# Attention rounds joined into one stream of units, with the softmax kept in PSUM

**Trace summary.** One profiled execution on the slowest core, in us unless ns is written; L12 is line 12 of the kernel. 1 busy time (PEld: TensorE's weight loads), 2 busy tenths in 40 slices (PEclk: granted clock), 3 DMA queues, 4 the chain that ended last, 5 costly groups with the idle time before them and its releaser, 6 DMA issues. The chain is left out here.

```text
span 3621.2 us, 66862 instructions
## 1 busy us (share of the span) xinstructions
PE 3160.9 (87%) x15256; PEld 2067.3 (57%) x15264; DVE 1884.5 (52%) x5577; ACT 1280.9 (35%) x3527; POOL 1557.8 (43%) x1335
## 2 busy tenths in 40 slices
PE   3599999999999999899999999999999986888887
PEld 2355666666666666565666666666666654545544
DVE  4255555555555555455555555555555553555655
ACT  1243343344334443343333434333343331222221
POOL 7444444444444444544444445454555441010010
PEclk8799999999999999999999999999999998999999
DMA  6633333333333333543333333333333334211110
GB/s 220 222 91 106 107 107 107 106 108 106 105 105 105 105 105 105 174 151 106 105 105 105 105 105 108 105 105 105 106 107 106 105 109 135 62 40 27 44 38 12
DMA packets 416407, 378.31 MB, mean 104 GB/s; under 512 B 83459, under 2 KB 347795, under 8 KB 415156
## 3 DMA queue, kind: packets, MB, share of 16 engines
q1 hardware_dynamic: 364676, 200.64, 19.1%
q0 software_dynamic: 50640, 174.92, 15.4%
q10 hardware_dynamic: 864, 0.63, 0.1%
HBM read 341.75 MB, written 25.85 MB: 102 GB/s over the span
## 5 line engine op out<-in xcount | busy, mean ns | idle before, releaser
L418 ACT ACTIVATE p_sb<-s_sb,nmax 128x544 f32<-128x544 f32 x512 | 383.1, 748 | 1087.1 <-DVE nmax L517 1020.5
L356 PEld LDWEIGHTS ps_oT<-pT,v_sb 128*128 128x128 f32 x4096 | 532.8, 197 | 395.1 <-ACT pT L426 200.2
L356 PE MATMUL ps_oT<-pT,v_sb 128*128 128x128 f32 x4096 | 584.1, 287 | 138.4 <-ACT pT L426 98.4
L289 PE MATMUL ps_t<-wqkv,xT 128*128 128x512 f32 x1536 | 694.0, 595 | 7.1 <-DMA xT<-x1T_scratch 7.1
L183 POOL DMA_INDIRECT v_sb<-in_v_rows_w,v_row x512 | 500.2, 977 | 284.8 <-issue 127.2
L517 DVE CUSTOM_DVE_ANT_0 s_sb<-ps_s,mask,nmax_new 128x416 f32<-128x416 f32 x512 | 333.4, 651 | 303.4 <-PE ps_s L330 221.9
L330 PE MATMUL ps_s<-k_sb,qT 128*128 128x416 f32 x1024 | 458.0, 535 | 0.0
L313 PE MATMUL ps_t<-wo,oT 128*128 128x512 f32 x1024 | 450.6, 593 | 0.4 <-ACT oT L434 0.4
L289 PEld LDWEIGHTS ps_t<-wqkv,xT 128*128 128x128 f32 x1536 | 278.6, 191 | 287.7 <-issue 280.3
L198 POOL TENSOR_SCALAR ss<-ss 128x12 f32<-128x12 f32 x64 | 13.0, 203 | 973.6 <-DVE ss L495 971.1
L533 DVE TENSOR_SCALAR_CACHE_REDUCE p_sb<-p_sb,rinv 128x544 f32<-128x544 f32 x512 | 399.1, 779 | 18.0
(11 more groups left out here) (223 smaller groups left out, 4328.2 us busy)
## 6 DMA issues: line engine op xcount, KB each, us to landing
k_sb<-in_kT SPq DMA_DIRECT2D x2048, 64.0 KB
xT<-x1T_scratch POOLq DMA_DIRECT2D x32, 256.0 KB
tab<-rope_scratch POOLq DMA_DIRECT2D x32, 256.0 KB
v_sb<-in_v_rows_w,v_row POOLq DMA_INDIRECT x512
wo<-in_wo_w POOLq DMA_DIRECT2D x2, 4096.0 KB, 14.2
v_new<-v_raw SPq DMA_DIRECT2D x128, 64.0 KB
y_scratch<-y_sb SPq DMA_DIRECT2D x32, 256.0 KB
wqkv<-in_wqkv_w SPq DMA_DIRECT2D x6, 1024.0 KB, 12.8
```

Of the source, the lines that this page charges most:

```text
L289: m = e.matmul(ps_t[bank_of(t)][:, :], xT[:, k, :], wqkv[:, k, 512 * t:512 * t + 512], start=k == 0, stop=k == KC - 1)
L356: e.matmul(ps_oT[:, :], v_sb[:, b % 2, c, h * D:(h + 1) * D], pT[:, u % 2, c, :], start=c == 0, stop=False)
L418: e.activation(p_sb[:, u % 2, :], s_sb[:, u % 2, :], ACT.Exp, bias=nmax[:, u % 2:u % 2 + 1], scale=-1.0, accum_out=rsum[:, u % 2:u % 2 + 1 ...
```

**Timings so far.**

| what | value |
|---|---|
| median of 3 runs | 3618.35 us (3615.21 to 3618.89) |
| the profiled execution | 3622.93 us, span 3621.2 us |
| PE busy (matmul) | 3160.9 us, 87% |
| PEld busy (weight load) | 2067.3 us, 57% |
| DVE busy | 1884.5 us, 52% |
| ACT busy | 1280.9 us, 35% |
| POOL busy | 1557.8 us, 43% |
| window 1400.00 to 1490.70: PE busy | 82.78 us of 90.70 |
| the same window: DVE, ACT, POOL busy | 47.48, 35.38, 46.32 us |
| granted clock of TensorE in it | 0.98 |

**Task.**

```python
q = x @ Wq.T; k = x @ Wk.T; v = x @ Wv.T           # 32 query heads, 8 key heads of 128
q, k = rope(rmsnorm(q)), rope(rmsnorm(k))
kc, vc = k_cache[block_table], v_cache[block_table] # 512 cached tokens of each sequence
k_all, v_all = concat([kc, k]), concat([vc, v])     # 544 keys
scores = where(valid, q @ k_all.T * SCALE, -1e30)   # cached tokens up to seqlen, all new ones
o = softmax(scores) @ v_all
out = o @ Wo.T
...
```

**Change tried.** The round no longer has a part of its own between the units. Each slot u issues the scores two units ahead and the transposes one unit ahead, over the end of the round too, and weighs unit u; half a projection tile, a step of the output product and a tile of the query transposes stand between these. A unit's 544 scores stand in one buffer over two PSUM banks, and mask, exponential and norm read them there; mask and exponential also write there. The transposes of the new keys go to the free rest of the same buffer. The scores of the last 128 keys are made per unit, not once for four heads. Squares of the projection are written back to PSUM. Queries and outputs have two buffers each, two rounds are unrolled in a loop, and the transfers, gathers and waits are moved accordingly.

```diff
-    s_new = sb("s_new", [P, 2, HKH, KEYS2], F32)
-    s_sb = sb("s_sb", [P, 2, KEYS], F32)
+    qT = sb("qT", [P, 2, HKH, GB, REP, S], F32)
+    oT = sb("oT", [P, 2, HQH, P], F32)
+    FROM, TURNED = 512 - KEYS1, 768
+    ps_s = [pb(f"ps_s{i}", [P, 1024], F32) for i in range(2)]
+    scores = lambda u: ps_s[u % 2][:, FROM:FROM + KEYS]
+    turned_new = lambda u: ps_s[u % 2][:, TURNED:TURNED + P]
...
-    TILE_AT = [0, 1, 2, 4, 7, 14]
+    TURN_AT = {8: 0, 9: 1, 10: 2, 11: 3, 12: 4}
+    OUT_AT = {6: (0, 2), 7: (2, 4), 8: (4, 5), 9: (5, 7), 10: (7, 8), 11: (8, 10), 12: (10, 11), 13: (11, 13), 14: (13, 14), 15: (14, 16)}
+    PLACE_AT = {0: (0, 1), 4: (0, 2), 8: (0, 3), 13: (1, 0)}
...
+    def ahead(r, u, n):
+        if u + n < UNITS:
+            return r, u + n
+        return None if last(r) else (r + 1, u + n - UNITS)
...
         def _(e):   # TensorE
-            def score(r, u):
+            def score(r, u, i):
...
-                wait(e, masked, n - 1)
-                e.matmul(ps_s[u % 2][:, 0:KEYS1], qT[:, h, b, :, :].rearrange("p r s -> p (r s)"), k_sb[:, b % 2, 0:PAGES1, h, :],
-                         start=True, stop=True).then_inc(scored, 1)
+                wait(e, normed, n - 1)
+                wait(e, p_copied_v, n - 1)
+                q = qT[:, i, h, b, :, :].rearrange("p r s -> p (r s)")
+                e.matmul(ps_s[u % 2][:, FROM:512], q, k_sb[:, b % 2, 0:PAGES1, h, :], start=True, stop=True)
+                e.matmul(ps_s[u % 2][:, 512:FROM + KEYS], q, k_sb[:, b % 2, PAGES1:NPP + 1, h, :], start=True, stop=True).then_inc(scored, 1)
...
             def turn_p(r, u):
                 n = UNITS * r + u
                 e.wait_ge(normed, n + 1)
-                wait(e, p_copied_a, 2 * n)
+                wait(e, p_copied_a, n)
+                wait(e, p_copied_v, n - 1)
...
+            def body(r, i):
                 for u in range(UNITS):
+                    h0, h1 = (u, u + 1) if last(r) else OUT_AT[u] if u in OUT_AT else (0, 0)
+                    if ahead(r, u, 2) is not None:
+                        score(*ahead(r, u, 2), i if u + 2 < UNITS else 1 - i)
+                    if u < NT and not last(r):
+                        project(r + 1, u, 0, 2)
+                    if h0 < h1 and not first(r):
+                        out_product(r - 1, 1 - i, h0, h0 + 1)
+                    if u in TURN_AT and not last(r):
+                        turn_q(r + 1, TURN_AT[u])
+                    if ahead(r, u, 1) is not None:
+                        turn_p(*ahead(r, u, 1))
+                    if u < NT and not last(r):
+                        project(r + 1, u, 2, KC)
+                    if h0 + 1 < h1 and not first(r):
+                        out_product(r - 1, 1 - i, h0 + 1, h1)
                     weigh(r, u)
...
         def _(e):   # ScalarE
             def exp(r, u):
                 n = UNITS * r + u
                 e.wait_ge(masked, n + 1)
-                wait(e, p_turned, n - 1)
-                e.activation(p_sb[:, u % 2, :], s_sb[:, u % 2, :], ACT.Exp, bias=nmax[:, u % 2:u % 2 + 1], scale=-1.0,
+                e.activation(scores(u), scores(u), ACT.Exp, bias=nmax[:, u % 2:u % 2 + 1], scale=-1.0,
                              accum_out=rsum[:, u % 2:u % 2 + 1]).then_inc(exped, 1)
...
         def _(e):   # VectorE
             def mask_scores(r, u):
...
+                e.tensor_tensor_reduce(out=scores(u), in0=scores(u), in1=mask[:, b % 2, :], scale=-SCALE, scalar=3e38,
+                                       op0=ALU.add, op1=ALU.min, accum_out=nmax[:, u % 2:u % 2 + 1]).then_inc(masked, 1)
             def norm(r, u):
...
-                e.tensor_scalar(p_sb[:, u % 2, :], p_sb[:, u % 2, :], rinv[:, u % 2:u % 2 + 1], None, ALU.mult, ALU.add,
-                                accum_out=p_total[:, u % 2:u % 2 + 1]).then_inc(normed, 1)
+                wait(e, p_turned, n - 1)
+                e.tensor_scalar(p_sb[:, u % 2, :], scores(u), rinv[:, u % 2:u % 2 + 1], None, ALU.mult).then_inc(normed, 1)
...
             def body(r):
                 for u in range(UNITS):
+                    if ahead(r, u, 2) is not None:
+                        mask_scores(*ahead(r, u, 2))
+                    if 1 <= u <= NQT and not last(r):
+                        sums(r + 1, u - 1)
+                    if ahead(r, u, 2) is not None:
+                        norm(*ahead(r, u, 2))
+                    if ahead(r, u, 1) is not None:
+                        copy_pT(*ahead(r, u, 1))
+                    if ahead(r, u, 2) is not None:
+                        mask_next(*ahead(r, u, 2))
```

More of the change, by code:

```diff
@@ L31 @@
 PAGES1 = NPP + 1 - P // PSIZE
-KEYS1, KEYS2 = PAGES1 * PSIZE, P
+KEYS1 = PAGES1 * PSIZE
 ROUNDS = HALVES * GROUPS
@@ L55, in attention @@
     tmp = sb("tmp", [P, 3 * HT // 5, D // 2], F32)
-    qT = sb("qT", [P, HKH, GB, REP, S], F32)
+    qT = sb("qT", [P, 2, HKH, GB, REP, S], F32)
     kT_new = sb("kT_new", [P, HKH, P], F32)
     v_new = sb("v_new", [P, GB, HKH * D], F32)
-    mask = sb("mask", [P, GB, KEYS], BF16)
-    s_new = sb("s_new", [P, 2, HKH, KEYS2], F32)
-    nmax_new = sb("nmax_new", [P, 2], F32)
-    s_sb = sb("s_sb", [P, 2, KEYS], F32)
+    mask = sb("mask", [P, 2, KEYS], BF16)
     nmax = sb("nmax", [P, 2], F32)
@@ L69, in attention @@
     pT_new = sb("pT_new", [P, 2, P], F32)
-    oT = sb("oT", [P, HQH, P], F32)
+    oT = sb("oT", [P, 2, HQH, P], F32)
     y_sb = sb("y_sb", [P, HID], F32)
-    ps_s = [pb(f"ps_s{i}", [P, L], F32) for i in range(2)]
-    ps_new = pb("ps_new", [P, 512], F32)
+    FROM, TURNED = 512 - KEYS1, 768
+    ps_s = [pb(f"ps_s{i}", [P, 1024], F32) for i in range(2)]
     ps_pT = pb("ps_pT", [P, LC * P], F32)
-    ps_pTn = pb("ps_pTn", [P, 512], F32)
     ps_oT = pb("ps_oT", [P, P], F32)
     ps_t = [pb(f"ps_t{i}", [P, 512], F32) for i in range(2)]
-    ps_q = [ps_new, ps_s[0], ps_s[1], ps_pT, ps_pTn]
+    scores = lambda u: ps_s[u % 2][:, FROM:FROM + KEYS]
+    turned_new = lambda u: ps_s[u % 2][:, TURNED:TURNED + P]
     dma_x, dma_tab, dma_bt = (sem(n) for n in ("dma_x", "dma_tab", "dma_bt"))
-    dma_vn, v_cleared = sem("dma_vn"), sem("v_cleared")
-    new_scored, new_copied, new_ready, placed, rows_ready = (sem(n) for n in ("new_scored", "new_copied", "new_ready", "placed", "rows_ready"))
+    dma_vn = [sem(f"dma_vn{b}") for b in range(GB)]
+    v_cleared, placed, rows_ready = (sem(n) for n in ("v_cleared", "placed", "rows_ready"))
     dma_k = [sem(f"dma_k{i}") for i in range(2)]
@@ L114, in rounds, with pairs @@
         body(0)
-        body(1)
-        with e.Fori(2, ROUNDS - 1) as r:
+        with e.Fori(1, ROUNDS - 1) as r:
             body(r)
         body(ROUNDS - 1)
+    def pairs(e, body):
+        body(0, 0)
+        body(1, 1)
+        with e.Fori(1, GROUPS // 2 - 1) as k:
+            for i in range(2):
+                body(2 * k + i, i)
+        for r in range(GROUPS - 2, GROUPS + 2):
+            body(r, r % 2)
+        with e.Fori(GROUPS // 2 + 1, GROUPS - 1) as k:
+            for i in range(2):
+                body(2 * k + i, i)
+        body(ROUNDS - 2, 0)
+        body(ROUNDS - 1, 1)
     is_ = lambda r, n: isinstance(r, int) and r == n
@@ L129, in _, with load_new @@
             e.wait_ge(dma_bt, 16)
+            def load_new(r, a):
+                wait(e, weighed, UNITS * (r - 1) + HKH * (a + 1))
+                e.wait_ge(raw_copied, NT * (r + 1))
+                e.dma_start(v_new[P - S:P, a, :], v_raw[S * a:S * a + S, :]).then_inc(dma_vn[a], 16)
             def body(r, half, g):
                 for b in range(GB):
[L133 to L138, removed]
                     pages = [e.value_load(bt[0:1, bass.ds(g * (GB * NPP) + b * NPP + j, 1)], min_val=0, max_val=PAGES - 1)
@@ L144, in body @@
                         e.dma_start(k_sb[:, b % 2, j, :, :], A["kT"][bass.ds(page * HALVES + half, 1), :, :, :].rearrange("a d h s -> (a d) h s")).then_inc(dma_k[b % 2], 16)
-                if not first(r):
-                    e.wait_ge(y_copied, r)
-                    e.dma_start(y_d[bass.ds(r - 1, 1), :, :].rearrange("a p n -> (a p) n"), y_sb[:, :]).then_inc(dma_y, 16)
+                    if b < 2 and not first(r):
+                        load_new(r, b + 2)
+                    if b == 1 and first(r):
+                        for a in range(GB):
+                            e.wait_ge(raw_copied, NT)
+                            e.dma_start(v_new[P - S:P, a, :], v_raw[S * a:S * a + S, :]).then_inc(dma_vn[a], 16)
+                    if b == 1 and not first(r) and not is_(r, 1):
+                        e.wait_ge(y_copied, r - 1)
+                        e.dma_start(y_d[bass.ds(r - 2, 1), :, :].rearrange("a p n -> (a p) n"), y_sb[:, :]).then_inc(dma_y, 16)
+                    if b >= 2 and not last(r):
+                        load_new(r + 1, b - 2)
             body(0, 0, 0)
-            with e.Fori(1, GROUPS) as g:
+            body(1, 0, 1)
+            with e.Fori(2, GROUPS) as g:
                 body(g, 0, g)
```

(210 more changed lines are left out.)

32 lines of the change are left out of this document (3 added, 29 removed).

**After the run.** Run time went up by 5.1%.

The changed kernel takes 3803.29 us (median of 8 runs, 3798.05 to 3807.47), the kernel before 3618.49 us beside it: a ratio of 1.051, 95% interval 1.0499 to 1.0522. It is 185 us slower, where 243 us less was predicted.

The account below looks back on a forecast made before the run. TensorE, with holes, was taken to bound the kernel, the softmax loop its short slots: 36 + 47 = 83 us a round, 7.7 us saved over 32 rounds, 3618 - 246 = 3372, near 3375 us, range 3250 to 3500.

Parts of the forecast that it names:

- Transfers of keys and values get four slots each, and I expect no wait for them.: Loading of keys and values: each transfer has four slots of the stream, with no wait expected.
- the sum: Whole kernel: six slots of about 6.0 us and ten of about 4.7 us, 83 us a round, near 3375 us.
- TensorE bounds it, with holes.: Round of 16 units, 90.8 us before the change: TensorE sets it, yet waits 37.6 us ahead of the weighing alone.
- the saving of 246 us: Whole kernel: 7.7 us saved a round over 32 rounds, taking 3618 us to 3372 us.
- Slots of 6.0 us with a projection, about 4.7 us without, a round of 83 us.: TensorE's stream: six slots with a projection, ten short ones held by the softmax loop, 36 + 47 = 83 us.
- The wait for VectorE's copy of the last transpose: Short slots: scores' PSUM buffer frees only after VectorE norms the next unit and copies the last transpose, 0.29 us.
- 78 was forecast: TensorE's stream per round: slots of about 6.0 us with a projection and 3.5 to 4.8 us without, 78 us.
- the 5 us that were to bring 78 up to 83: Ten short slots: the softmax loop stretches them from 3.5 to 4.8 us to about 4.7 us each.
- The softmax loop on PSUM: Per unit: score 1.1, mask 0.9, exponential 0.85, reciprocal and norm 1.0, copy 0.29, handovers 0.6, about 4.7 us.
- The strongest way to be slower: Mask, exponential, norm each 0.5 us more on PSUM: loop 6.2, round 99, kernel about 3880 us; chance of any slowdown 0.06.

**Why the prediction was wrong.**

The prediction was 3375 us and faster; the kernel takes 3803 us and is slower. The main cause is the SyncE queue, which loads the keys. In one round it has 88.5 us of work of its own, about 45.3 us of it reading 64 page numbers out of the block table, 3.6 us at the turn of its loop and 37 us issuing 64 key transfers, all in order. The change moved the transfers of new values to places in that order where SyncE has to wait for them (for the projected v and for weighed units: 42.3 us of recorded waits between 1400 and 2200 us, 7.9 us before), so that SyncE came to 95.6 us a round, the keys of about two batches a round came late (69 waits, 4.6 us on average), and TensorE waited 314.5 us for keys, against 98.5 us before. That made the kernel slower: with the new values issued by ScalarE instead, and nothing else changed, it took 3532.64 us, 271 us less, and was faster than the kernel before (in the round looked at, SyncE spends 6.35 us on the wait for v and 2.2 us on issuing the new values). With the page numbers read once ahead of all rounds (which leaves out the look-up, so that the same 16 pages are loaded every time), and all transfers kept, the changed kernel took 3405 us and no wait for keys was left.

Point by point:

- **"Transfers of keys and values get four slots each, and I expect no wait for them."** This is the step that failed: the sum had no term for SyncE, whose own work of 88.5 us is more than the whole round of 83 us that was forecast. The transfers are quick; their issuing isn't. Four short slots are about 4 x 4.6 = 18 us, while a batch costs SyncE about 11 us of reading and 8.4 to 10.9 us of issuing, at least 19 us together, and it has to wait for v in the same order. The long slots, 24 us for four, would let it catch up, but there it stands before the transfer of new values until v is projected (6.35 us in the round looked at). With the new values issued by ScalarE alone, the kernel took 3532.64 us: 271 of the 398 us that reading the pages once returned.
- **"TensorE bounds it, with holes."** Half right. It was busy 82.78 of 90.70 us, but in the kernel before SyncE worked all but 7.9 of 800 us and had the same period, 90.1 us. Reading the pages once in the kernel before took it from 3617 to 3513 us. Filling TensorE's holes could not bring the round below what SyncE needs. So the saving of 246 us was counted from a round that SyncE held at about 90 us: with the pages read once in both kernels the stream was only 3513 - 3405 = 108 us faster, and that 3405 us lies near the forecast of 3375 does not confirm the sum.
- **Slots of 6.0 us with a projection, about 4.7 us without, a round of 83 us.** Right, where keys are there in time: with the pages read once the slots with a projection take 6.02 us, a round 82.43 us, and so the ten others 4.6 us on average. The wait for VectorE's copy of the last transpose, which was to set the short slots, is then TensorE's largest wait in the attention, 89.3 us. The parts were off in opposite directions, though, which is luck: TensorE was busy 79.5 us of that round where 78 was forecast, and the waits for that copy came to 2.8 us a round and not to the 5 us that were to bring 78 up to 83.
- **The softmax loop on PSUM.** Right. Mask, exponential and norm took 0.73, 0.69 and 0.78 us on PSUM, 2.64 us from the mask's start to the norm's end, where the sum had 0.9 + 0.85 + 1.0 = 2.75 us. The strongest way to be slower that was named, half a microsecond more for each of them, did not occur; the loss came from an engine that the sum had left out.
- **The sum.** Between the two kernels before and after, TensorE's waits for keys grew by 314.5 - 98.5 = 216 us and its busy time by 3204.5 - 3160.9 = 44 us, matmuls at half the clock behind the waits among it. Waits for the transposed probabilities fell by 98.4 us. That makes 162 of the 178 us by which the span grew; the rest are small terms.

What would have shown it before the run: the timeline of SyncE alone, where, in the kernel before, gaps of 12 to 15 us, which the recorded waits (7.9 of 800 us) don't explain, stand ahead of batches of key transfers. The profile's busy shares leave out register and issuing instructions, so a queue that works all the time appears in no busy column.

**What to carry to other kernels.**

Before shortening the path of the busiest engine, add up the period of each queue that starts transfers, register reads and issuing included; if it fills the round, it is a bound of its own, whatever the DMA share says. In an in-order issuing queue, a small transfer that waits for late work holds up every later one, and the register reads behind it too (271 us here, its own issuing included): give it to an engine that has just passed the same wait. And before a saving is counted from the holes of the busiest engine, ask what else has the period of the round; if another queue has it, the holes are that queue's, and filling them returns less (108 us here, where 246 were counted).

**What the runs showed of the hardware.**

Reading one page number into a register of SyncE took about 0.70 us (16 in 11.2 us), and issuing one transfer of 64 KB at a register's address 0.52 to 0.68 us (16 in 8.36 to 10.91 us, in the round looked at). At each of the 27 turns of SyncE's loop in the changed kernel, 2.7 to 4.1 us passed between the closing branch and the next instruction, with no wait recorded; with the page reading moved out of the loop it was 0.2 to 0.3 us. Whether the shorter loop body is the reason was not tested. After an idle stretch of 5.6 us TensorE's granted clock was 0.50 (1.2 instead of 2.4 GHz) over the next 5 us, and after one of 6.1 us it was 0.68 over the next 5.1 us, so that a late batch of keys cost more than its wait: 6.34 us from the late score at 2068.57 to the next, where the same slot took 4.44 us with the pages read once and the keys in time.
